# Attention of a two-layer transformer kernel, recast as 16 feature steps a batch

### Which function is being tuned?

```
def _phi(x, rf, m):
    norms_sq = jnp.sum(x * x, axis=-1, keepdims=True)
    proj = jnp.einsum('bhtd,md->bhtm', x, rf)
    scale = jnp.exp(-norms_sq * 0.5) / math.sqrt(m)
    return jnp.concatenate([jnp.cos(proj), jnp.sin(proj)], axis=-1) * scale
Q, K, V = (heads(wq), heads(wk), heads(wv))          # 16 heads of 16 features
Qf = _phi(Q, rf, m)                                   # m = 64
Kf = _phi(K, rf, m)
KV = jnp.einsum('bhnd,bhnv->bhdv', Kf, V)
QKV = jnp.einsum('bhnd,bhdv->bhnv', Qf, KV)
K_sum = jnp.sum(Kf, axis=2)
Z = jnp.maximum(jnp.einsum('bhnd,bhd->bhn', Qf, K_sum)[..., None], 1e-06)
out = (QKV / Z).transpose(0, 2, 1, 3).reshape(B, T, D)
return out @ wo.T
...
h = _layernorm(x, axis=-1) * (1 + ca) + sa
x = x + ga * _L0_attn_ref(h, ...)
```

### Which lines change?

Each batch becomes 16 steps, 8 of keys and 8 of queries. A step projects two banks of 512 columns, with the contraction split into two row tiles of 64 rows (two of four banks; the others hold the next step). The features become the stationary operand, 128 x 128, and the moving operand is 34 columns: 16 value columns and the key weight, of two heads. So the result is token-major, numerator and denominator come out of one product, the sums need no transposes, and the denominator and its reciprocal have 128 x 32 elements for each quarter batch. The result is then transposed for the output projection. Heads, values and norms of this and of the next batch stand between the steps. The modulation is folded into ScalarE's copy of the transposed h, the gate into the output weights (GpSimd), GpSimd normalises, and VectorE adds the result to x. ScalarE runs its batches unrolled. In setup 4 more small transposes and one more copy give the first layer's scale and shift as columns.

```diff
-        mm = [bank(f"mm{i}") for i in range(2)]
-        dd = [bank(f"dd{i}") for i in range(2)]
-        up = [bank(f"u{i}") for i in range(2)]
-        acc = [bank(f"acc{i}") for i in range(2)]
+        u = [bank(f"u{i}") for i in range(4)]
+        acc = st.enter_context(nc.psum_tensor("at_acc", [P, 2, 512], F32))
+        mm, dd = bank("mm"), bank("dd")
...
+            def normal(b):
+                for t in range(TPB):
+                    T = b * TPB + t
+                    pool.tensor_scalar(h[:, t], x[:, T], mean[:, T:T + 1], rstd[:, T:T + 1], ALU.subtract, ALU.mult
+                                       ).then_inc(h_ready, 1)
...
+            def gate(b):
+                pool.tensor_tensor(wo_gated[:], w["woT"][:],
+                                   modb[:, b, GATE_A, :].unsqueeze(1).to_broadcast([P, KD, D]), ALU.mult).then_inc(gated, 1)
...
+            def project(b, s, opening=False):
+                if not opening:
+                    pe.wait_ge(frac_ready, 2 * (b * STEPS + s) - 2)
+                bk = u[2 * (s % 2):2 * (s % 2) + 2]
+                if s < KSTEPS:
+                    pe.wait_ge(k_done, b * FILLS + KD * (s // TPG + 1))
+                    for j in range(KD):
+                        for r in range(2):
+                            q = slice(r * ROWS, (r + 1) * ROWS)
+                            i = pe.matmul(bk[r][:, j * 256:(j + 1) * 256], kT[q, j, s * P:(s + 1) * P],
+                                          rf[q, r * 256:(r + 1) * 256], start=True, stop=True)
+                            if j == KD - 1:
+                                i.then_inc(u_ready, 1)
+                else:
+                    n, c = (s - KSTEPS) // 2, (s - KSTEPS) % 2
+                    g, j = n // KD, n % KD
+                    pe.wait_ge(q_done, b * FILLS + n + 1)
+                    for r in range(2):
+                        q = slice(r * ROWS, (r + 1) * ROWS)
+                        pe.matmul(bk[r][:, :], rf[q, (2 * r + c) * P:(2 * r + c + 1) * P], qT[q, j, g * G:(g + 1) * G],
+                                  start=True, stop=True).then_inc(u_ready, 1)
...
+            def consume(b, s, first):
+                pe.wait_ge(feat_ready, 2 * (b * STEPS + s) + 2)
+                if s < KSTEPS:
+                    if s % 2 == 0:
+                        pe.wait_ge(va_done, b * V2 + s // 2 + 1)
+                    if s == 0 and not first:
+                        pe.wait_ge(o_done, b * FILLS)
+                    for cs in range(2):
+                        for p in range(PAIRS):
+                            j, r, c = p // HP, p % HP // 2, p % 2
+                            i = pe.matmul(acc[:, cs, p * 34:(p + 1) * 34],
+                                          kf[:, s % 2, cs, r, j * 256 + c * P:j * 256 + (c + 1) * P],
+                                          va[:, s, 2 * p:2 * p + 2, :].rearrange("p h v -> p (h v)"),
+                                          start=s == 0 and p == 0, stop=s == KSTEPS - 1, skip_group_check=True)
+                else:
+                    n, c = (s - KSTEPS) // 2, (s - KSTEPS) % 2
+                    j = n % KD
+                    if s == KSTEPS:
+                        pe.wait_ge(kv_done, b + 1)
+                    elif c == 0:
+                        pe.wait_ge(o_done, b * FILLS + n)
+                    for t in range(TPG):
+                        for r in range(2):
+                            for cs in range(2):
+                                p = 2 * r + c
+                                at = (t % 2) * HP * 34 + p * 34
+                                i = pe.matmul(acc[:, t // 2, at:at + 34], qf[:, n % 2, p, cs, t * P:(t + 1) * P],
+                                              kv[:, cs, j * HP + p].rearrange("p h v -> p (h v)"),
+                                              start=c == 0 and t % 2 == 0 and r == 0 and cs == 0, stop=c == 1 and cs == 1,
+                                              skip_group_check=True)
+                i.then_inc(consumed, 1)
...
+            def beside(b, s, first, last):
+                kq, v, o4, wo = b * FILLS, b * V2, b * FILLS, b * V2
+                if s == 0:
+                    pe.wait_ge(*((k_done, FILLS) if first else (oT_done, o4 - 1)))
+                    heads("wqT", 0, 0, mm, q_ready)
+                    pe.wait_ge(*((va_done, 1) if first else (x_done, wo - 2)))
+                    values(1)
+                if s == 1 and not first:
+                    pe.wait_ge(q_done, kq + 1)
+                    pe.wait_ge(o_done, o4)
+                    turn_o()
...
+                if s == 5:
+                    pe.wait_ge(q_done, kq + 4)
+                    pe.wait_ge(va_done, v + 4)
+                    norms(nq_ready)
+                if s == 6:
+                    if not last:
+                        turn_h(b + 1, 0, 0, mm)
+                    if not first:
+                        pe.wait_ge(nq_done, b + 1)
+                        write_out(3)
+                if s == 7 and not last:
+                    pe.wait_ge(*((nq_done, 1) if first else (x_done, wo)))
+                    turn_h(b + 1, 0, 1, dd)
+                    pe.wait_ge(hT_done, kq + FILLS + 1)
+                    turn_h(b + 1, 1, 0, mm)
+                if s == 8 and not last:
+                    pe.wait_ge(hT_done, kq + FILLS + 2)
+                    turn_h(b + 1, 1, 1, dd)
+                    pe.wait_ge(hT_done, kq + FILLS + 3)
+                    heads("wkT", 0, 0, mm, k_ready)
...
+                if s == 11:
+                    if not last:
+                        pe.wait_ge(k_done, kq + FILLS + 3)
+                    pe.wait_ge(o_done, o4 + 1)
+                    turn_o()
+                    if not last:
+                        pe.wait_ge(k_done, kq + FILLS + 4)
+                        norms(nk_ready)
+                if s == 12 and not last:
+                    pe.wait_ge(ks_done, b + 2)
+                    values(0)
+                if s == 13:
+                    pe.wait_ge(oT_done, o4 + 1)
+                    pe.wait_ge(o_done, o4 + 2)
+                    turn_o()
+                if s == 14:
+                    pe.wait_ge(gated, b + 1)
+                    pe.wait_ge(oT_done, o4 + 2)
+                    pe.wait_ge(*((x_done, wo) if last else (va_done, v + V2 + 1)))
+                    write_out(0)
+                if s == 15:
+                    pe.wait_ge(x_done, wo + 1)
+                    write_out(1)
+                    pe.wait_ge(o_done, o4 + 3)
+                    turn_o()
...
+            def copy_hT(b, g, j, bk):
+                act.wait_ge(hT_turned, b * FILLS + fill(g, j))
+                act.activation(hT[:, j, g * G:(g + 1) * G], bk[:, :], ACT.Identity, scale=mod_col0[:, 1, j, b:b + 1],
+                               bias=mod_col0[:, 0, j, b:b + 1]).then_inc(hT_done, 1)
...
+            def copy_kv(b):
+                act.wait_ge(consumed, b * STEPS + KSTEPS)
+                for cs in range(2):
+                    for hh in range(2):
+                        q = slice(hh * FEAT, (hh + 1) * FEAT)
+                        i = act.activation(kv[q, cs, :, hh, :],
+                                           acc[q, cs, 0:PAIRS * 34].rearrange("p (n h v) -> p n h v", h=2, v=DH + 1)[:, :, hh, :],
+                                           ACT.Copy)
+                i.then_inc(kv_done, 1)
...
+            def features(b, s):
+                N = 2 * (b * STEPS + s)
+                if s < KSTEPS:
+                    if s >= 2:
+                        act.wait_ge(consumed, b * STEPS + s - 1)
+                    out = [kf[:, s % 2, :, i] for i in range(2)]
+                else:
+                    n, c = (s - KSTEPS) // 2, (s - KSTEPS) % 2
+                    if n >= 2:
+                        act.wait_ge(consumed, b * STEPS + s - 3)
+                    out = [qf[:, n % 2, 2 * i + c] for i in range(2)]
+                at = 2 * (s % 2)
+                for i in range(2):
+                    act.wait_ge(frac_ready, N + i + 1)
+                    if N > 3:
+                        act.wait_ge(feat_ready, N + i - 3)
+                    act.activation(fabs[:, at + i], frac[:, at + i], ACT.Abs).then_inc(fabs_ready, 1)
+                    act.activation(out[i][:, 1], frac[:, at + i], ACT.Sin, scale=2 * math.pi)
+                for i in range(2):
+                    act.wait_ge(fabs_ready, N + i + 1)
+                    act.activation(out[i][:, 0], fabs[:, at + i], ACT.Sin, scale=-2 * math.pi,
+                                   bias=half_pi[:, 0:1]).then_inc(feat_ready, 1)
...
+            def evacuate(b, s, first, last):
+                if s == 0:
+                    copy_q(b, 0, 0)
...
+                if s == 6:
+                    raise_floor(b)
+                if s == 11:
+                    copy_oT(b, 0)
...
+                if s == 8:
+                    copy_hT(b + 1, 1, 1, dd)
+                    copy_k(b + 1, 0, 0, mm)
...
+                if s == 11:
```

(317 more changed lines are left out.)

356 lines of the change are left out of this document (60 added, 296 removed).

### What did one profiled run look like?

One profiled execution on the slowest core, in us unless ns is written; L12 is line 12 of the kernel. 1 busy time (PEld: TensorE's weight loads), 2 busy tenths in 40 slices (PEclk: granted clock), 3 DMA queues, 4 the chain that ended last, 5 costly groups with the idle time before them and its releaser, 6 DMA issues. The chain is left out here.

```text
span 2217.6 us, 26676 instructions
## 1 busy us (share of the span) xinstructions
PE 1617.6 (73%) x8604; PEld 1250.7 (56%) x8604; DVE 1311.9 (59%) x2608; ACT 866.2 (39%) x1524; POOL 613.8 (28%) x406
## 2 busy tenths in 40 slices
PE   2889888897598809999999401334159999999970
PEld 0425243342487708888888300224159899999970
DVE  6374656647466557777777566898523434343465
ACT  0474746656233304445554102212133535344320
POOL 0001010100213454444444473413710111110146
PEclk7899999999699959999999755555579999999995
DMA  6600000000001154444444231011222212222125
GB/s 218 251 1 0 1 0 0 0 1 1 29 1 38 42 204 143 142 142 151 151 149 136 64 93 71 0 38 39 95 89 71 77 42 86 72 84 86 47 81 164
DMA packets 116359, 171.81 MB, mean 77 GB/s; under 512 B 9912, under 2 KB 84024, under 8 KB 116032
## 3 DMA queue, kind: packets, MB, share of 16 engines
q1 hardware_dynamic: 104000, 137.37, 18.8%
q0 software_dynamic: 12288, 33.57, 4.7%
HBM read 108.73 MB, written 62.18 MB: 77 GB/s over the span
## 5 line engine op out<-in xcount | busy, mean ns | idle before, releaser
L2123 PE MATMUL ex_gp<-ex_hT,w_part 128*128 128x432 f32 x1152 | 248.7, 371 | 27.1 <-DVE ex_aT L2227 25.3
L2123 PEld LDWEIGHTS ex_gp<-ex_hT,w_part 128*128 128x128 f32 x1152 | 221.5, 195 | 42.8 <-DVE ex_aT L2227 31.1
L2152 PE MATMUL ex_yp<-ex_aT,w_part 128*128 128x432 f32 x1152 | 230.7, 359 | 0.0
L1876 POOL TENSOR_TENSOR w_part<-staging,w_part 128x2048 fp32r<-128x2048 f32 (+1 forms) x44 | 163.2, 3727 | 242.4 <-ACT w_part L1939 242.4
L2152 PEld LDWEIGHTS ex_yp<-ex_aT,w_part 128*128 128x128 f32 x1152 | 214.4, 188 | 8.4
L2181 ACT ACTIVATE ex_gp<-ex_gp 128x432 f32<-128x432 f32 x192 | 99.6, 519 | 294.0 <-PE ex_gp L2123 294.0
L2227 DVE TENSOR_TENSOR ex_aT<-ex_gp,ex_aT 128x432 fp32r<-128x432 f32 x192 | 114.0, 606 | 134.2 <-ACT ex_aT L2185 134.2
L1287 POOL DMA_INDIRECT slots<-dn_hall,put x128 | 133.7, 1045 | 136.1 <-DVEq L1596 99.1
L2089 POOL TENSOR_TENSOR w_part<-staging,w_part 128x2048 fp32r<-128x2048 f32 x14 | 63.9, 4581 | 375.3 <-ACT w_part L2177 375.3
L1983 DVE TENSOR_TENSOR ex_aT<-ex_a,ex_aT 128x512 fp32r<-128x512 f32 x92 | 159.9, 1738 | 2.3
L491 POOL TENSOR_TENSOR at_oT<-at_sums,at_den 128x512 f32<-128x512 f32 x16 | 20.3, 1270 | 454.1 <-DVE at_den L843 427.7
(11 more groups left out here) (293 smaller groups left out, 3142.0 us busy)
## 6 DMA issues: line engine op xcount, KB each, us to landing
slots<-zero SPq DMA_DIRECT2D x70, 256.0 KB, 3.2
staging<-L_ffn_w SPq DMA_DIRECT2D x16, 1024.0 KB, 8.5
staging<-L_ffn_gate_w SPq DMA_DIRECT2D x23, 512.0 KB, 4.7
staging<-L_ffn_up_w SPq DMA_DIRECT2D x23, 512.0 KB, 5.8
staging<-L_ffn_down_w SPq DMA_DIRECT2D x23, 512.0 KB, 6.7
ex_rows<-slots SPq DMA_DIRECT2D x23, 512.0 KB, 4.0
y<-ex_ysb SPq DMA_DIRECT2D x23, 512.0 KB, 3.0
ex_rows<-slots SPq DMA_DIRECT2D x24, 432.0 KB
```

Source lines behind the costliest of these rows:

```text
L1876: i = pool.tensor_tensor(w_part[par][:, 1, c], staging[par][:, c], w_part[par][:, 0, c].bitcast(F32), ALU.subtract)
L2123: mm = pe.matmul(gp[f % NA][:, 0:BLK], w_part[s // NB1 % 2][:, pw, c:c + P], hT[:, ph, k, :], start=k == 0 and q == 0, stop=k == KD - 1 an ...
L2152: mm = pe.matmul(yp[j][:, 0:BLK], w[:, pw, c:c + P], aT[:, pa, k, :], start=k == 0 and q == 0, stop=k == FK - 1 and q == 2)
```

### How long did it take before?

| | |
|---|---|
| time, median of 3 runs | 2223.67 us (2218.76 to 2227.06) |
| the profiled execution | 2220.44 us, span 2217.6 us |
| mean granted TensorE clock | 0.853 |
| busy over the span: PE, PEld, DVE, ACT, POOL | 1617.6, 1250.7, 1311.9, 866.2, 613.8 us |

### What did the forecast say?

TensorE was taken to bound the attention: 112 us a batch against 124, 48 us over four batches, less some 10 for opening and tail, so 38 off, rounded down for unseen waits: 2190 us, range 2160 to 2242.

### Faster or slower?

Run time went up by 4.8%.

The changed kernel takes 2330.26 us (2321.68 to 2336.64, 4 runs) against 2223.93 us: slower, ratio 1.0478, 95% interval 1.0433 to 1.0523. The profiled execution took 2325.34 us.

What follows compares the result with a forecast made beforehand.

Steps and rivals of the forecast that it cites:

- the price of a narrow pass: Attention feature products: 512 passes of 34 columns a batch at 0.109 us each, 56 us, 21 more than before.
- the 14 of the forecast: Attention projections: from 27 to 14 us a batch if the two row tiles run side by side.
- a falling clock: TensorE's clock falling during the attention's narrow products: would cost still more, no size; no own chance, slower 0.20 in all.
- the strongest way to the other side: Projection row tiles running one after the other: 14 us more a batch, about 2240 us; no own chance, slower 0.20 overall.
- The waits: Attention: VectorE about 58 and ScalarE near 76 us a batch, under TensorE's 108; only about 2 us forced wait, plus batch edges.
- The rest of the sum: Attention time apart from the clock: 112 us a batch against 124, 48 us saved over four batches.
- the opening and the tail: Start and end of the attention, where nothing overlaps: longer, taking back some 10 of the 48 us.
- unseen waits: Waits not found in the attention: the reason the 38 us gain was rounded down.
- TensorE's work would rise: TensorE in the attention: work per batch up from roughly 100 to 108 us, so the gain must come from waits.

### Why was the prediction wrong?

**Main cause.** The forecast was 2190 us, some 34 us faster; the kernel became 106 us slower. The granted clock of TensorE in the attention fell to 0.78 on average (0.94 before), in stretches at half clock, 1.2 GHz, although TensorE had work all the time (494.5 us busy of 500). The products of 34 columns, and the norms of 8, did it. With 102 columns in the feature products, of which 34 are used, the clock was 0.95 and the time 2222.8 us; with the norms widened as well, 0.99 and 2203.6 us. So the falling clock costs some 2330.3 - 2203.6 = 127 us. Four points line up: attention clock 0.78, 0.87 (one run), 0.95, 0.99 with 34, 68, 102 columns, and 102 in the norms too; time 2330, 2266, 2223, 2204 us.

**The step that failed** was the price of a narrow pass, and with it that TensorE's work was added up at full clock. The price was taken from the norms before, 32 passes of 8 columns in 3.5 us, 0.109 us each, which stood between values and heads at a granted clock of 1.00 (196 to 200 us), and was spread over 512 passes a batch: 56 us. At full clock it was nearly right: 32 passes of 34 columns took 3.58 us from start to start, 0.112 each. But a short row at full clock does not show what the clock does when half of the time is such rows: in the changed kernel the same 32 passes took 3.66 us in one step and about 7 in another. All of them were busy 151.5 + 141.4 us, 73 us a batch for the 56:

```profile
L578 PE MATMUL at_acc<-at_kv,at_qf 128*128 128x34 f32 x1024 | 151.5, 317 | 3.6 <-ACT at_qf L775 3.6
...
L562 PE MATMUL at_acc<-at_va,at_kf 128*128 128x34 f32 x1024 | 141.4, 305 | 0.0
```

The projections between them slowed down too, to 26 us a batch (53.5 + 50.6 us in all) for the 14 of the forecast. The forecast named a falling clock in half a sentence, as costing "more still", gave it no price and left it outside the range; it was the case that came.

The trace before had a sign of it, right behind the row that was priced. The 16 passes of 512 columns that make the heads took 7.03 us in front of the norms and 8.81 us behind them, from 200.02 us on, and so in each of the four batches. The granted clock there went from 1.00 to 0.50, with TensorE busy 2.00 of 2.00 us:

```profile
182.76 7.03 PE L573 MATMUL at_mm<-at_hT,at_wkT 128*128 128x512 f32 x16
```

```profile
196.00:200.00 4.00, 4.00 (x36) 3.92 (x35) 0.00 (x0) 0.00 (x0) 0.00 (x0) 1.00 0.00 0
202.00:204.00 2.00, 2.00 (x3) 0.67 (x2) 0.00 (x0) 1.08 (x2) 0.00 (x0) 0.50 0.00 0
```

**A busy TensorE** is not one at full clock: in the changed kernel it was busy 4.00 us of 4.00 at 0.50, again and again. The Trainium skill, in "TensorE: Matmul & The Clock Gate", section "What's actually happening", ties the gate to how busy TensorE has been and calls the slow level the idle one. A reader would pass this kernel by that rule: it has hardly an idle gap. The trace differs, and it decides: busy in the profile is not what the clock follows here.

**The row tiles** were named as the strongest way to the other side, one after the other, for 55 us more. That did not happen: a projection of two row tiles took 1.06 us, the same over all rows 1.81. The Trainium skill, in "TensorE: Matmul & The Clock Gate", section "Part 3: Packing small matmuls", has tiles in different rows of the array run at the same time; the trace agrees. The gain of about 48 us of TensorE work was worth nothing under the falling clock: with the tiles undone the kernel took 2330.1 us, as with them.

**The waits** were right. The forecast said that TensorE would hardly wait and that VectorE and ScalarE would stay below it: from 100 to 640 us TensorE waited 5.4 us in two waits, and from 100 to 600 us VectorE was busy 174 us and ScalarE 257. A slow TensorE hides waits, so the kernel with 102 columns in products and norms, at 0.99, is the better test: TensorE was busy 419 us of 430, VectorE 189 and ScalarE 271.

**The rest of the sum** was some 14 us short (2203.6 for 2190 at nearly full clock): a batch took 117.2 us and not 112. A pass of 0.114 us, with 102 columns, for 0.109 makes 512 x 0.005 = 2.6 us a batch, and a row-tiled projection of 1.06 for the assumed 0.86 us (14 us for 16) makes 16 x 0.20 = 3.2. So four batches gained 28 us and not 48. The first transpose behind the attention starts 21.6 us earlier than before (558.4 us), so the opening and the tail took some 6 us back and not 10; and 4 us the forecast had kept for unseen waits. The forecast also held that TensorE's work would rise, from 100 to 108 us a batch. It did: 382 us busy of 447 before and 419 of 430 in that wide kernel are an estimated 106 and 114 us a batch.

At nearly full clock the change is a gain of 1% (2203.6 us, ratio 0.990). Whether the new arrangement earned it is not shown: the attention before ran at 0.94, and 0.06 of its 447 us, an estimated 27 us at most, is what a full clock might have given that kernel.

Why the clock falls stays open: it fell with few columns a pass and came back with more, and no run here shows what the chip goes by.

### What carries over to other kernels?

When features or other large operands become the stationary side and a few columns stream past them, price the pass at both clock levels: read the granted clock by short stretches, behind the priced row as well as in it, and do not take a busy TensorE for one at full speed. Where a pass takes as long with more columns, as 32 passes did here (3.66 us with 34 and 3.71 with 102), idle columns can be filled at almost no cost. An arrangement in which more of the columns are useful would be the better form of that; no run here tries one. And a rival that is named must have its price and its share of the range.

### What was not expected of the hardware?

- The clock fell to half with TensorE busy throughout: 0.50 in two neighbouring stretches of 4.00 us busy of 4.00, in the changed kernel's products of 34 columns and norms of 8. In the kernel before it fell the same way, to 0.50 at 202 to 204 us, right behind the norms.
- Work added to TensorE can be free: 64 x 0.75 us of longer projections went with a clock of 0.84 for 0.78 in the attention and left the time at 2330 us; a pass with three times the columns took the same time at full clock (3.71 for 3.66 us per 32) and brought 107 us back.
